# Issuing the edge loads and the gathers of a 64-node group in three parts, in a graph layer's scatter stage

## The edit

The 9 edge loads of a window, and its 9 gathers, are each issued as three parts of three. The gathers' parts are released by s_prod at 4(w-1), 4(w-1)+1 and 4(w-1)+2: at the start of window w-1, and after its chunks 0 and 1. The edge loads' parts are released at 4(w-1)+1, +2 and +3: after chunks 0, 1 and 2 of window w-1. Windows 0 and 1 load as before. The scatter by 32 nodes, the waits of VectorE and the copies that raise s_turn stay as they are.

```diff
             for w in range(1, NW):
                 sp.load(rows[0:PER[w]], row_of[0:1, w * G:w * G + PER[w]])
-                if w >= 2:
-                    sp.wait_ge(s_prod, CHUNKS * (w - 1))
-                load_edge_rows(w % 2, 0, PER[w])
+                for third in range(3):
+                    if w >= 2:
+                        sp.wait_ge(s_prod, CHUNKS * (w - 1) + 1 + third)
+                    load_edge_rows(w % 2, 3 * third, min(3 * third + 3, PER[w]))
...
-            def gather_sources(b, at, n):
-                for i in range(n):
+            def gather_sources(b, at, n, first=0):
+                for i in range(first, n):
                     pool.indirect_dma_start(x1[b][:, i, :], None, xn_d,
                                             bass.IndirectOffsetOnAxis(ap=ssel[:, at + i:at + i + 1], axis=0)).then_inc(s_x1[b], 16)
...
                 if w >= 2:
                     pool.wait_ge(s_prod, CHUNKS * (w - 1))
                     pool.tensor_copy(spare[:, 8 + w:9 + w], eps_c[0:1, :]).then_inc(s_turn, 1)
-                gather_sources(w % 2, w * G, PER[w])
+                for third in range(3):
+                    if w >= 2 and third:
+                        pool.wait_ge(s_prod, CHUNKS * (w - 1) + third)
+                    gather_sources(w % 2, w * G, min(3 * third + 3, PER[w]), 3 * third)
                 if w >= 2:
                     pool.tensor_copy(spare[:, 18 + w:19 + w], eps_c[0:1, :]).then_inc(s_turn, 1)
```

## The program it belongs to

```python
xn = _layernorm(x, axis=-1)                          # x is 625 x 512, float32
# gnn: 10625 edges sorted by dst, edge_attr is 10625 x 512, 64 paths over 16 segments of 32
x1 = xn[src].reshape(-1, 16, 32)
x2 = edge_attr.reshape(-1, 16, 32)
contrib = path_coeffs[None, :, None] * x1[:, i1, :] * x2[:, i2, :]
edge_out = jnp.zeros(...).at[:, i3, :].add(contrib)
gnn = jnp.zeros((625, 512)).at[dst].add(edge_out.reshape(-1, 512))
x = x + gnn + linear_attention(xn)
x = x + moe_ffn(_layernorm(x))
```

## Where the time went without the edit

| | |
|---|---|
| median of 3 runs | 993.78 us |
| the profiled execution's own time | 993.74 us |
| its span in the trace | 991.7 us |
| scatter stage: first to last product on VectorE | 29.2 to 287.9 us |
| products (line 1235) on VectorE | 640, 234.8 us busy, mean 447 ns |
| gathers (line 692) on GpSimd | 79, 108.5 us busy |
| edge loads (line 500) | 79 in the loop and before it, 256 KB each |
| mean granted TensorE clock | 0.952 |

### One profiled run, no edit

How to read it: one execution, slowest core, us unless ns; L and a number is a source line. 1 busy time by engine, 2 the same in 40 slices (tenths; PEclk the granted TensorE clock), 3 DMA queues, 4 the chain that set the end, 5 groups by cost and what they waited for, 6 DMA issues and landing times. The chain is left out here.

```text
span 991.7 us, 21562 instructions
## 1 busy us (share of the span) xinstructions
PE 852.1 (86%) x7785; PEld 549.4 (55%) x7785; DVE 547.0 (55%) x1625; ACT 255.1 (26%) x573; POOL 286.4 (29%) x271
## 2 busy tenths in 40 slices
PE   2487897976674889999999999999999999998991
PEld 1243454633341776666565666667666765655660
DVE  7998999999889872333232423333323333333216
ACT  2112111222301232232222222332233223223230
POOL 5675444433001022222222222223222221222111
PEclk9689998989898889999999999999999999999996
DMA  8766576545289607989889999999988999999966
GB/s 278 260 222 218 199 272 251 212 173 207 96 248 397 255 16 249 341 341 389 332 288 351 375 403 414 380 358 400 388 322 294 403 403 378 380 371 366 402 250 253
DMA packets 76935, 300.76 MB, mean 303 GB/s; under 512 B 13730, under 2 KB 14119, under 8 KB 58548
## 3 DMA queue, kind: packets, MB, share of 16 engines
q1 hardware_dynamic: 57256, 254.21, 68.1%
q0 software_dynamic: 17280, 38.48, 10.8%
q10 hardware_dynamic: 2252, 6.06, 1.6%
HBM read 290.26 MB, written 26.62 MB: 320 GB/s over the span
## 5 line engine op out<-in xcount | busy, mean ns | idle before, releaser
L1870 PE MATMUL bank<-arena,low 128*64 128x256 f32 x2048 | 242.0, 385 | 1.7 <-issue 1.7
L1235 DVE TENSOR_TENSOR arena<-arena 128x288 f32 (+1 forms) x640 | 234.8, 447 | 11.8 <-POOL spare L714 4.4
L1870 PEld LDWEIGHTS bank<-arena,low 128*64 128x64 f32 x2048 | 140.7, 137 | 76.2 <-issue 14.6
L1711 PE MATMUL bank<-arena,multi 128*32 128x256 f32 x1584 | 117.9, 430 | 59.7 <-DVE arena L1235 59.7
L1895 PE MATMUL bank<-arena,low 128*64 128x256 f32 x1392 | 161.3, 379 | 1.4 <-ACT low L992 1.4
L755 POOL DMA_INDIRECT low<-xr_d,idx x64 | 90.1, 1408 | 241.3 <-DVE place L1466 179.1
L759 POOL DMA_INDIRECT y_d<-low,place x64 | 67.6, 1056 | 264.2 <-ACT low L999 182.6
L1895 PEld LDWEIGHTS bank<-arena,low 128*64 128x64 f32 x1392 | 101.4, 137 | 50.3 <-ACT low L992 1.6
L1711 PEld LDWEIGHTS bank<-arena,multi 128*32 128x32 f32 x1584 | 59.2, 122 | 113.1 <-issue 47.3
L692 POOL DMA_INDIRECT arena<-xn_d,ssel x79 | 108.5, 1373 | 36.7 <-issue 22.1
L999 ACT ACTIVATE low<-bank,gcol 64x256 f32<-64x256 f32 x174 | 81.6, 469 | 106.1 <-PE bank L1895 105.0
(11 more groups left out here) (220 smaller groups left out, 712.7 us busy)
## 6 DMA issues: line engine op xcount, KB each, us to landing
arena<-in_L_ffn_Wg_dram SPq DMA_DIRECT2D x64, 1024.0 KB, 9.6
arena<-in_L_ffn_Wu_dram SPq DMA_DIRECT2D x64, 1024.0 KB, 12.6
arena<-in_L_ffn_Wd_dram SPq DMA_DIRECT2D x64, 1024.0 KB, 9.2
arena<-in_edge_attr_dram SPq DMA_DIRECT2D x88, 256.0 KB
arena<-y_d SPq DMA_DIRECT2D x5, 1250.0 KB, 6.5
sums_d<-arena ACTq DMA_DIRECT2D x18, 256.0 KB, 7.1
arena<-sums_d SPq DMA_DIRECT2D x4, 896.0 KB
arena<-in_L_mix_W_qkv_dram SPq DMA_DIRECT2D x2, 1024.0 KB, 18.5
```

The source lines that it names most:

```text
L1235: return dve.tensor_tensor(prod[:, buf, 0:n, EXT * p:EXT * p + EXT], x1[b][:, 0:n, bass.ds(i1, EXT)], x2[b][:, 0:n, bass.ds(i2, EXT)], ALU ...
L1711: ins = pe.matmul(bank[2 * b + c // 2][at:at + 32, 256 * (c % 2):256 * (c % 2) + 256], pair[:, pairs, i, 32 * s:32 * s + 32], prod[:, buf, ...
L1870: ins = pe.matmul(out_bank[64 * h:64 * h + 64, w * HF:(w + 1) * HF], xgT[:, b, k, 64 * o:64 * o + 64], gu[:, slot, w, k, h * HF:(h + 1) * HF],
```

## Measured

The kernel now needs 3.4% more time.

The changed kernel took 1027.64 us (median of 10 runs, 1021.15 to 1035.67) against 994.25 us before (10 runs, 991.72 to 999.25). The ratio is 1.0335, with a 95% interval of 1.0296 to 1.0373: 3.35% slower, outside the predicted range. The profiled execution took 1031.17 us, with a span of 1029.2 us, 37.5 us longer than before.

A forecast was written before the change was run, and what follows sets the result against it. VectorE's products were taken to bound the scatter stage, with steady windows unchanged; 993.8 us less 2 us from window 1's shorter hold gave 991.8, predicted as 992 us, range 987.5 to 999 us.

The forecast's parts named there:

- The last three gathers need about 3 x 1.47 + 0.3 = 4.7 us of the 6 us of chunk 2, so the wait at chunk 3 is met too: Gathers' third part, issued during chunk 2: done in about 4.7 us of 6, so VectorE would not wait at chunk 3.
- I read it as a gather stuck behind transfers not yet finished: Window 1: the 10.06 us gather, with VectorE held 3.69 us before chunk 3, was put down to unfinished transfers.
- the 2 us that I expected to win: Window 1: with three edge loads ahead of the gather instead of nine, VectorE's hold falls by 0.7 to 3.7 us.
- The products are the bound, and the steady windows gain nothing from spread transfers: Scatter stage: VectorE's products, 0.37 us apart, bound it; spreading transfers uses a resource nobody waits for, so steady windows stay.
- The edge loads land in about 5 us of the 6.5 they have: Last three edge loads, released one chunk ahead: 2.2 us transfer plus some 2.5 us issue and flight, 1.5 us to spare.
- The other side: Edge loads over a microsecond late in 8 windows, or slow gather keeping 10 us: some 6 us, 1000 us; slower, chance 0.26.

## Review

### Why the prediction was wrong

**Main cause.** GpSimd's gathers, issued back to back from a moment at which VectorE stood still, run beside VectorE's products at 1.2 us each. Cut into three parts, the second part begins after GpSimd has paused 3.07 us, in the middle of an unbroken run of products, and its first gather is held until that run ends: 12.35 us in windows 2 to 5 of the profiled execution. VectorE must not begin chunk 3 before all gathers are issued, so it waits 7.5 us in each of these windows, 43.6 us in all instead of 3.7. With the gathers alone in parts the kernel took 1029.18 us; with the edge loads alone in parts 996.04 us; with all parts kept and VectorE pausing 0.5 us where each begins, 999.72 us; with a semaphore wait among the gathers at which GpSimd doesn't stand still, 993.69 us, the time of the kernel before.

**"The last three gathers need about 3 x 1.47 + 0.3 = 4.7 us of the 6 us of chunk 2, so the wait at chunk 3 is met too".** This step, which put the cost of the split gathers at nothing, failed, and it carries the miss. The 1.47 us was read from gathers that followed each other without a pause; the change makes GpSimd pause. Behind the pause a gather took 12.35 us, and the second part, not the third, was held.

**"I read it as a gather stuck behind transfers not yet finished".** Wrong too, and it hid the warning. The kernel before already had a gather of 10.06 us in window 1, from 66.19 to 76.25 us, and another of 10.95 us in window 0. The end of the first lay 0.8 us after VectorE had gone idle at 75.42 us, and from 72 to 76 us, while it was still held, the DMA engines moved nothing, so there was no unfinished transfer to be stuck behind. Stretches of the kernel before (from:to, length, busy us of TensorE's matmuls, its weight loads, VectorE, ScalarE and GpSimd, granted clock, DMA share, GB/s):

```profile
72.00:74.00 2.00, 2.00 (x18) 1.35 (x11) 2.00 (x7) 0.00 (x0) 2.00 (x1) 1.00 0.00 0
74.00:76.00 2.00, 1.14 (x12) 0.63 (x14) 1.43 (x4) 1.24 (x3) 2.00 (x1) 1.00 0.00 0
```

With one small VectorE operation moved out of the way of the gathers, and the transfers left as they were, the gather took 1.17 us and the kernel 3.8 us less. So the 2 us that I expected to win through lighter traffic weren't there: in the changed kernel the hold of window 1 grew from 3.69 to 6.19 us, since four gathers instead of two stood behind the held one. The held one was the fifth, not the seventh that the prediction followed; it started at 66.20 us, where the slow one of the kernel before had started (66.19), and took the same 10.06 us, though the edge loads now came in parts.

**The products are the bound, and the steady windows gain nothing from spread transfers.** Right: the products' busy time is 235.1 us against 234.8, and nothing was won in any window.

**The edge loads land in about 5 us of the 6.5 they have.** Right in the main, and tested where nothing stretched the chunk: with the edge loads alone in parts VectorE waited for none of them, and the last part issued in window 2, from 104.6 to 105.6 us, took 4.4 us at most from issue to landing, so that all three were in by 110.0 us, 5.4 us after the first was issued. That kernel took 1.0021 (1.0000 to 1.0043) of the time before. In the changed kernel the holds of up to 7.5 us ahead of chunk 3 gave the last part more time than the prediction counted on. The fear of a late edge load came true once: in the profiled execution of the kernel with both in parts and VectorE pausing at each, one such load held VectorE for 1.24 us.

**The other side, "the slow gather takes its 10 us from its later start; together some 6 us".** The right thing to fear, but priced for one window only, as if what made a gather slow stood in window 1 alone. In the changed kernel a gather was held in each of windows 1 to 8, and VectorE stood still for it at chunk 3 in seven of them.

The Trainium skill, page "SBUF — State Buffer", section "Who interferes with whom", states that a VectorE instruction with two SBUF inputs contends with a GpSimd instruction that reads SBUF. The products have two such inputs, and the gathers take their row numbers from a tile in SBUF (ssel). The held gathers agree with it: most of them end 0.81 us after the run of products. The same page, section "SBUF: two separate sides", calls the shared ports an exclusive lock that whoever starts first holds for the whole instruction, the other being fully blocked. Taken over the lengths that the trace records, that differs from this case: gathers of 1.17 us ran beside products spaced 0.37 us, and neither was blocked. The measurement decides. That these ports are what holds the gathers is not shown by any run.

### What to carry to other kernels

A duration read from a back-to-back stream holds for that stream only. Before you put waits between GpSimd's indirect DMAs, look whether the first one behind a wait would start inside an unbroken run of VectorE's two-input operations. If it would, keep the stream whole and start it where VectorE pauses, or give VectorE a pause there (0.5 us each here, against holds of 7.5 us). And for any single instruction that takes ten times its usual length, compare its end with the ends of the other engines' runs, and look whether the DMA engines moved anything meanwhile, before you blame the traffic.

### What the runs showed of the hardware that was not expected

- A gather that comes after a pause of GpSimd (3.07 us) into a run of products is held, and ends 0.8 us after the run (107.38 after 106.57, 287.01 after 286.20), or 0.9 us after the start of a VectorE operation of another kind in the run (233.24 after 232.33). With the gathers alone in parts one of the four such gathers of windows 2 to 5 was let in amid the run, after 6.45 us instead of 12.35. One that follows its forerunner by 0.30 us in such a run takes 1.17 us, and the products don't slow down: with a semaphore wait already met among the gathers, 40 products took 14.84 us while such gathers ran, as long as while a gather was held.
- One VectorE operation of 0.14 us on a single element, between products and during the stream of gathers, was enough to have the next gather of that stream held for 10.06 us, and moving it won 3.8 us. Such an operation doesn't always do this: in window 6 of the changed kernel three small operations from 232.33 to 232.80 came before the end of the held gather, and the three gathers behind it took 0.95 to 1.17 us each beside the products that followed.
- Open: how long a pause of GpSimd may be before the next gather is held (0.31 us was harmless by itself, 2.40 us was not), what in VectorE's small operation does it, what let the one gather in amid a run, and whether products with one SBUF input would hold gathers as well. None of these was tried.
